# Four reorderings around V: two in the V projection's start, two in the first heads of attention

### What is the reference?

```python
xn = layernorm(x)                                   # x: (2, 1024, 1024) float32, eps 1e-5, no affine
q, k, v = (xn @ wq), (xn @ wk), (xn @ wv)           # 32 heads of 32
q, k = rotary(q), rotary(k)
probs = softmax(where(causal, q @ k.T / sqrt(32), min))
attn = (probs @ v) @ wo
ffn = xn @ dequantize(W_q, scale, zero).T           # 4-bit values, groups of 64
out = x + attn + ffn
```

### Which lines change?

Four things are reordered; no instruction is added or removed.

1. `wv_high(4)` goes ahead of tile 2's normalisation on ScalarE, `wv_low(1)` ahead of `inverse(2)` on VectorE.
2. The spread of wv's scale (`diagonal_to_all`) goes behind the sixth float32 chunk of tile 0 in place of the seventh, and `rows_to_diagonal` ahead of tile 1's copy.
3. The low half of the first Q weight goes ahead of tile 15's statistics, whose `deviation(9)` follows.
4. In attention, `v_high` of a piece goes from the start of the next head's body to the end of the head that fills the piece, ahead of that head's last cast. Piece 1 has its second half, four chunks, in head 0's first two units, and head 0's own filler follows from its fourth unit on.

```diff
@@ norm_act @@
             wv_high(3)
+            wv_high(4)
             normal(2)
             x_high(2)
-            for c in range(4, IC):
+            for c in range(5, IC):
                 wv_high(c)
...
-                if t == 6:
-                    deviation(9)
...
             v_high(6)
+            deviation(9)
             normal(15)
@@ norm_dve @@
             transposed(0)
+            rows_to_diagonal(dve, chain, 0, WV, WV + 1, banks[7])
             transposed(1)
-            rows_to_diagonal(dve, chain, 0, WV, WV + 1, banks[7])
             scales_from(dve, chain, 0, WV, WV + 1, banks[7])
...
             wv_low(0)
+            wv_low(1)
             inverse(2)
-            for c in range(1, IC):
+            for c in range(2, IC):
                 wv_low(c)
...
                 if t == 6:
+                    dve.wait_ge(s_xl, 12)
+                    split_low(dve, 0, 0)
                     stat(15)
                     variance(9)
-                    dve.wait_ge(s_xl, 12)
-                    split_low(dve, 0, 0)
@@ norm_pe @@
-                if c == 6:
+                if c == 5:
                     pe.wait_ge(s_id, 13)
                     diagonal_to_all(pe, 0, WV, WV + 1, banks[7])
@@ attn_act @@
             for n in range(PAIRS):
-                if n + AHEAD - 1 < FIRST_F:
-                    v_high(act, n + AHEAD - 1)
                 exps(n, 0)
                 exps(n, 1)
                 high(n, 0)
+                if n == 0:
+                    v_high(act, 1)
                 exps(n, 2)
...
                 exps(n, 8)
+                if n + AHEAD < FIRST_F:
+                    v_high(act, n + AHEAD)
                 high(n, 5)
@@ attn_dve @@
-                if n + AHEAD - 1 < FIRST_T:
+                if 0 < n and n + AHEAD - 1 < FIRST_T:
                     evacuate(n + AHEAD - 1)
                 maxima(0, 2)
+                if n == 0:
+                    evacuate(1)
@@ attn_pe @@
-            for p in range(2):
-                fill(piece(pe, p, piece_bank(p), range(IC)), IC)
+            second = piece(pe, 1, piece_bank(1), range(IC))
+            fill(piece(pe, 0, piece_bank(0), range(IC)), IC)
+            fill(second, 4)
...
-                    if filler is not None and u >= 1:
-                        fill(filler, 1 if n > 0 else (0, 2, 1)[min(u - 1, 2)])
+                    if n == 0:
+                        fill(second, (2, 2, 0)[min(u, 2)])
+                        fill(filler, (0, 0, 0, 2, 1, 2, 1, 1, 1)[u])
+                    elif filler is not None and u >= 1:
+                        fill(filler, 1)
```

### Where does the old version spend its time?

How to read it: one execution, slowest core, us unless ns; L and a number is a source line. 1 busy time by engine, 2 the same in 40 slices (tenths; PEclk the granted TensorE clock), 3 DMA queues, 4 the chain that set the end, 5 groups by cost and what they waited for, 6 DMA issues and landing times.

```text
span 1258.3 us, 28547 instructions
## 1 busy us (share of the span) xinstructions
PE 1240.8 (99%) x10631; PEld 678.8 (54%) x10631; DVE 958.2 (76%) x2352; ACT 792.1 (63%) x1279; POOL 841.1 (67%) x618
## 2 busy tenths in 40 slices
PE   8999999999999999999999999999999999999999
PEld 5444444444444445555566666666665666566544
DVE  7757789889895668888888888888888888887121
ACT  4654122122230059889888988889888988888600
POOL 2333333333333258999999999999999999999600
PEclk9999999999999999999999999999999999999999
DMA  7669736355733135466564333443584663442241
GB/s 301 192 140 222 187 125 194 129 166 172 213 118 113 42 76 89 71 132 110 83 173 128 102 101 113 136 144 117 134 184 133 138 174 98 118 109 59 85 143 51
DMA packets 198920, 167.15 MB, mean 133 GB/s; under 512 B 100736, under 2 KB 158592, under 8 KB 198784
## 3 DMA queue, kind: packets, MB, share of 16 engines
q1 hardware_dynamic: 182464, 149.60, 45.8%
q10 hardware_dynamic: 16320, 15.73, 4.0%
HBM read 95.68 MB, written 55.71 MB: 120 GB/s over the span
## 4 chain that ended last, share of the span: by engine, by line
PE 46%; SPq 3%; ACT 1%; issue 0%; POOL 0%; DMA 0%; DVE 0%; ACTq 0%
PE bank L235 8%; PE bank L236 8%; PE bank L237 8%; PE bank L1633 7%; PE bank L889 7%; PE bank L1660 5%; PE bank L1661 2%; SPq L1330 2%; SPq L1293 0%; PE bank L896 0%; ACT arena L1495 0%; POOL arena L1427 0%; SPq L1316 0%; DMA arena<-arena 0%; SPq L950 0%
## 5 line engine op out<-in xcount | busy, mean ns | idle before, releaser
L1427 POOL TENSOR_TENSOR arena<-arena 128x768 f16<-128x768 f32 x384 | 622.0, 1644 | 41.4 <-ACT arena L1502 38.2
L1502 ACT ACTIVATE arena<-arena 128x768 f16<-128x768 f32 x384 | 323.0, 841 | 10.2
L906 DVE CUSTOM_DVE_ANT_0 bank<-bank,arena 128x128 f32<-128x128 f32 (+3 forms) x512 | 245.2, 499 | 72.5 <-PE bank L889 72.2
L1495 ACT ACTIVATE arena<-bank 128x512 f32<-128x512 f32 x448 | 254.7, 583 | 20.1 <-PE bank L1633 19.7
L235 PE MATMUL bank<-wslot,xnT_h 128*128 128x512 f16 x632 | 239.8, 379 | 5.1 <-DVE arena L1566 5.1
L237 PE MATMUL bank<-wslot,xnT_l 128*128 128x512 f16 x632 | 238.7, 378 | 0.0
L236 PE MATMUL bank<-wslot,xnT_h 128*128 128x512 f16 x632 | 238.5, 377 | 0.0
L1633 PE MATMUL bank<-arena 98*128 98x128 f16 (+3 forms) x1152 | 219.5, 271 | 1.4 <-ACT arena L1495 0.8
L889 PE MATMUL bank<-arena 96*128 96x512 f16 (+3 forms) x768 | 220.3, 326 | 0.2 <-DVE arena L909 0.2
L1071 POOL TENSOR_TENSOR arena<-arena 128x512 f32<-128x512 f32 x32 | 50.5, 1579 | 227.3 <-DVE arena L1137 227.2
L1272 PE MATMUL bank<-xnT_h,arena 128*128 128x512 f16 x512 | 194.1, 379 | 0.9 <-issue 0.9
(11 more groups left out here) (129 smaller groups left out, 1605.8 us busy)
## 6 DMA issues: line engine op xcount, KB each, us to landing
arena<-in_L_attn_x SPq DMA_DIRECT2D x34, 256.0 KB, 3.1
arena<-v_scr SPq DMA_DIRECT2D x64, 130.0 KB, 2.4
q_scr<-arena ACTq DMA_DIRECT2D x64, 128.0 KB
w_scr<-arena SPq DMA_DIRECT2D x32, 256.0 KB, 3.2
arena<-q_scr SPq DMA_DIRECT2D x64, 128.0 KB, 2.5
arena<-k_scr SPq DMA_DIRECT2D x64, 128.0 KB, 2.5
wslot<-w_scr SPq DMA_DIRECT2D x16, 512.0 KB, 4.3
y_scr<-arena SPq DMA_DIRECT2D x32, 256.0 KB, 2.2
```

What stands on the lines that cost most here:

```text
L906: nc.vector.tensor_tensor_reduce(src, src, later_keys[:, 512 - w:512], 1.0, -3.0e38, ALU.add, ALU.max, dst).then_inc(s_max, 1)
L1427: nc.gpsimd.tensor_tensor(p_l[:, n % 2, cs], p32[:, cs], p_h[:, n % 2, cs], ALU.subtract).then_inc(s_lop, 1)
L1495: act.activation(p32[:, 512 * u:512 * u + 512], src, ACT.Exp, scale=scales[n % H // HG]).then_inc(s_exp, 1)
L1502: act.activation(p_h[:, n % 2, at:end], p32[:, at:end], ACT.Copy).then_inc(s_hi, 1)
```

### How fast was the old version?

| what | value |
|---|---|
| device time, median of 3 | 1263.51 us |
| profiled execution, its own time | 1260.42 us |
| span of the profiled execution | 1258.3 us |
| TensorE busy | 1240.8 us (99%) |
| VectorE busy | 958.2 us (76%) |
| ScalarE busy | 792.1 us (63%) |
| GpSimd busy | 841.1 us (67%) |
| granted TensorE clock, mean | 1.0 of full speed |

### Faster or slower?

New time over old: 0.9909, so faster.

The changed kernel took 1251.96 us (median of 4 runs, 1251.0 to 1252.35), the kernel before 1263.28 us (median of 4, 1261.71 to 1265.0). The ratio is 0.9909, 95% interval 0.9895 to 0.9922: 11.3 us less. The profiled executions, 1252.3 and 1260.42 us, have spans of 1250.2 and 1258.3 us and differ by 8.1 us.

The account below looks back on a forecast made before the run. TensorE, busy for 99% of the span, was taken to bound the kernel, so only its idle time could go. 3.2 + 4.5 - 0.7 = 7.0 us, taken as 6.5, gave about 1257.0 us, range 1254.8 to 1260.3.

Parts of the forecast that it names:

- V's start: Waits for the low halves of wv ahead of Q and K: 3.2 us of 3.9 us counted as saved.
- the border between two heads: Attention: V's high cast ahead of the 0.84 us cast runs some 0.6 us sooner, emptying the 13 short waits.
- the price of a head's wait: Attention: TensorE's 14 listed waits for evacuation of a V piece, 4.5 us of 5.1 us counted as saved.
- the waits of the first two heads: Start of attention: the long 1.5 us wait goes; about 0.7 us is given back for new waits in head 0.
- the Q weight's move: Ahead of Q and K: moving the Q weight's low half only keeps room for the earlier arrival; no saving counted.
- The first wait: Start of V: TensorE's 1.7 us wait for wv's low halves goes, as the scale comes about 1.8 us sooner.
- The wait of 0.78 us: Start of V: statistics between the second and third low half leave a wait of about 0.7 us.
- The third wait: Before the fifth weight chunk of V: blamed on ScalarE's late cast, which now comes ahead of tile 2.
- The way to the other side: Attention: later last cast holds back GpSimd's low halves, 14 heads lose 0.5 us each, near 1266 us; chance of slower 0.03.

### Why the prediction missed

The forecast was 1257.0 us with a range down to 1254.8; measured were 1251.96 us. The direction was right and so were two of the places, V's start and the border between two heads; a third one, ahead of the first Q matmul, was put at nothing, and the size, 11.3 us in place of 6.5, was missed. The main cause of the gain is that V's high cast ran ahead of a head's last cast: with that cast put back alone, the kernel took 1258.61 us in place of 1251.96. The steps that failed are four terms of the sum: the price of a head's wait, the waits of the first two heads, the Q weight's move, and (too large) the start of V.

**The price of a wait in a head.** The step counted TensorE's listed waits for the evacuation of a V piece, 13 short ones of 0.28 us and one of 1.5 us, as 4.5 us saved of 5.1, and gave back 0.7 us in the first head. In place of this the 13 heads became 5.84 us shorter, 0.45 us each, 11.69 to 11.24 us. The idle time that the profile lists begins at the end of the last matmul, 0.38 us behind its start. In an unbroken stream the next one of 512 columns starts 0.216 us behind it. A listed wait of 0.28 us therefore costs 0.28 + (0.38 - 0.216) = 0.44 us. The Trainium skill, page TensorE: Matmul & The Clock Gate, section "Back-to-back issue gap", puts the gap of an isolated matmul at full clock at N/2.4 + 2.5 ns, 216 ns for 512 columns; the trace agrees with its 0.216 us. The about 131 ns that the same section gives for a sustained stream of pairs of a weight load and a matmul are not seen here: this stream of such pairs also runs at 0.216 us. For 13 waits the difference is 2.1 us, of the 4.8 us that were missed.

**The first two heads.** The step let the longest wait, 1.5 us, go as a whole and gave back 0.7 us for new waits, 0.8 us less. The two bodies took 23.75 us in place of 25.54, 1.8 us less. The wait of 1.49 us did not go but fell to 0.56 us, and one new wait of 0.39 us came. What the step left out is that three waits of 0.39, 0.24 and 0.29 us for ScalarE and VectorE went as well. With piece 1 split but the cast at its old place, these three were gone, the new one of 0.39 us was there, the wait of 1.49 us stood at 1.40, and the two bodies took 24.58 us: 1.0 us came with the split alone, the other 0.8 us with the cast.

**The Q weight's low half.** The step said that the move of this low half on VectorE, ahead of tile 15's statistics, only keeps room. It is worth 1.1 us: with it undone alone, the stretch from the first float16 V matmul to the first Q matmul took 78.34 us, with it 77.23 (the medians of the whole kernel differ by 0.5 us). TensorE stood idle for 0.91 us ahead of its first Q matmul in the kernel before, listed as a wait for issue, and the prediction left that line out when it took two waits for nearly all of TensorE's idle time; they are 9.0 of the 14.1 us listed. VectorE's four operations ended at 100.31 + 6.50 = 106.81 us, the matmul started at 106.91 us. They took 6.50 us because GpSimd subtracted in two operations from 101.27 us on; in the changed kernel they ran ahead of such a subtraction and took 2.74 us.

**The start of V.** The step counted as saved 3.2 of the 3.9 us that TensorE waits for the low halves of V's weight. The first wait, 1.7 us, went as forecast, and with it the start of the float16 V matmuls came to follow the load of wv and the float32 chunks: 28.50, 28.53 and 29.41 us in three traces with the old order, 26.84 to 27.78 us in five with the new, 1.5 us less on average, with 0.9 us between the traces of one order. The wait of 0.78 us became one of 0.68, as forecast. The third wait was blamed on ScalarE's late cast and did not go away: it moved from the fifth weight chunk to the sixth and stayed at 1.42 us. GpSimd's subtraction for tile 2, started at 32.20 us, held VectorE's low half up: it took 2.89 us in place of 1.27. With the subtraction held back until all low halves were done, all eight took 1.28 us and that wait was gone. So the start brought 1.6 us, half of the count.

**The way to the other side.** The fear was that the later last cast would hold back GpSimd, 0.5 us in each of 14 heads, for about 1266 us; 14 times 0.5 us on top of the forecast 1257.0 are 1264 us, and no row gives the rest. It did not happen: the 13 heads run at 11.24 us, exactly as long as the heads behind them, which have the same filler and no cast of V.

**The sum.** 1.5 + 0.1 + 1.1 + 1.8 + 5.8 = 10.3 us follow from the traces. The rest of the 11.3 us is partly TensorE's clock, which the prediction did not count. With attention in its old order, a mean clock of 0.997 to 0.999 stands beside 9 of the 21 executions whose clock is on record; with the changed attention, the cast put back included, beside none of 18. The kernel before has a median of 1262.56 us in its seven executions at full clock, 10.6 us above the changed kernel, and of 1264.16 us in the seven others. One traced execution lost 1.7 us to a fall of the clock behind the 1.49 us wait of the first heads. At 9 in 21 that is some 0.7 us on average, an estimate. Which of the waits matters, and whether the wait is the cause, stays open: with the cast put back a wait of 1.4 us remained, and no fall was seen in five executions. The first profile of the kernel before was also its shortest execution, 1260.42 us, with 45.86 us in the four heads that have DMA waits; the other traces show 46.38 to 47.70 us there, and the changed kernel's has the 47.70. This 1.84 us is most of why the two profiles differ by 8.1 us and the medians by 11.3.

### What carries over to other kernels?

Where one engine is busy for 99%, price its waits by the distance between the starts of its instructions, with and without the wait, and not by the listed idle time; count also the line whose releaser is "issue", after looking at what the other engines ended just before it. A step of half a microsecond in a chain of three engines is worth its price times the number of bodies. When an operation of VectorE takes twice its usual time, look for GpSimd in the same stretch before blaming the operations ahead of it.

### What did the runs show of the hardware?

VectorE's `scalar_tensor_tensor` with two inputs in SBUF was held up while GpSimd's `tensor_tensor` on SBUF ran: 2.89 us in place of 1.27 us, and four small ones 6.50 us in place of 2.74 us. The 2.89 us are the time to the end of the subtraction, 32.20 + 2.81 - 33.19 = 1.82 us, and then 1.07 us, somewhat under the usual duration. The other way round too, the one that began first was not held up: the low half that already ran when the subtraction began kept its 1.28 us, and the subtraction took 2.81 us in place of the 2.12 us that it took without a low half beside it. The Trainium skill, page SBUF — State Buffer, section "Who interferes with whom", says that a VectorE instruction with two SBUF inputs contends with a GpSimd instruction that reads SBUF; the traces agree.

TensorE's clock fell to half about 1 us behind a wait of 1.49 us and one of 1.61 us in a kernel that is otherwise busy throughout, in one execution and not in another with the same 1.49 us wait, so that wait alone does not bring it. A matmul of 512 columns then took 0.63 us in place of 0.38 us, at a granted clock of 0.50. I had counted a wait at its own length and not at what it may do to the matmuls behind it.
